# Where two attention heads' transposed rows come from, and which engine splits them, ahead of the attention loop

**Profile.** One profiled execution on the slowest core, in us unless ns is written; L12 is line 12 of the kernel. 1 busy time (PEld: TensorE's weight loads), 2 busy tenths in 40 slices (PEclk: granted clock), 3 DMA queues, 4 the chain that ended last, 5 costly groups with the idle time before them and its releaser, 6 DMA issues.

```text
span 919.9 us, 12335 instructions
## 1 busy us (share of the span) xinstructions
PE 811.0 (88%) x4631; PEld 349.3 (38%) x4631; DVE 759.2 (83%) x991; ACT 613.5 (67%) x1170; POOL 192.1 (21%) x163
## 2 busy tenths in 40 slices
PE   3698999999999999999999999999999987988022
PEld 2254333333333333333333333333333323865011
DVE  4588798988989898989898989989898721968887
ACT  2033777776877777777777777877777896502065
POOL 2044604092316350000000000000000001602354
PEclk9597999999999999999999999999999998988555
DMA  9994114222241505050505132241500000000002
GB/s 259 298 259 148 62 22 50 37 35 42 30 59 12 71 1 71 2 69 2 69 8 64 26 46 43 30 58 13 71 1 2 2 1 1 1 0 1 0 0 92
DMA packets 16006, 47.36 MB, mean 51 GB/s; under 512 B 4283, under 2 KB 10955, under 8 KB 11467
## 3 DMA queue, kind: packets, MB, share of 16 engines
q1 hardware_dynamic: 15659, 46.51, 26.3%
q10 hardware_dynamic: 288, 0.07, 0.0%
HBM read 33.98 MB, written 10.49 MB: 48 GB/s over the span
## 4 chain that ended last, share of the span: by engine, by line
PE 76%; DVE 14%; ACT 4%; issue 2%; SPq 2%; DMA 1%; POOL 1%; DVEq 0%; ACTq 0%
PE ps L440 28%; PE ps L429 28%; PE ps L405 14%; DVE t L1006 5%; PE ps L395 3%; ACT t L683 2%; DVE t L1283 2%; SPq L295 2%; DVE t L1155 1%; DVE t L1088 1%; ACT t L687 1%; POOL t L779 1%; PE ps L521 1%; DMA t<-t 1%; DVE t L1389 1%
## 5 line engine op out<-in xcount | busy, mean ns | idle before, releaser
L1006 DVE TENSOR_REDUCE t<-ps 128x1 f32<-128x1024 f32 x512 | 605.6, 1220 | 88.2 <-PE ps L405 84.9
L683 ACT ACTIVATE t<-ps 128x512 f32<-128x512 f32 x1024 | 532.3, 602 | 150.6 <-PE ps L429 148.8
L429 PE MATMUL ps<-t,t 50*128 50x512 f32 x1024 | 360.7, 446 | 1.4 <-ACT t L683 0.3
L405 PE MATMUL ps<-t,t 48*128 48x512 f32 x1024 | 304.1, 458 | 24.4 <-DVE t L1006 13.1
L429 PEld LDWEIGHTS ps<-t,t 50*128 50x128 f32 x1024 | 164.5, 186 | 311.0 <-ACT t L683 299.0
L440 PE MATMUL ps<-t,t 128*32 128x512 f32 x2048 | 274.3, 608 | 8.2 <-ACT t L683 8.2
L779 POOL TENSOR_TENSOR t<-t,t 128x256 f32<-128x256 f32 (+5 forms) x53 | 68.6, 1307 | 606.1 <-DVE t L1030 571.3
L405 PEld LDWEIGHTS ps<-t,t 48*128 48x128 f32 x1024 | 124.3, 187 | 60.9 <-DVE t L1006 29.0
L779 POOL TENSOR_TENSOR t<-t 128x512 f32<-128x512 f32 (+4 forms) x52 | 86.9, 1674 | 51.5 <-DVE t L1155 44.4
L440 PEld LDWEIGHTS ps<-t,t 128*32 128x32 f32 x2048 | 40.4, 108 | 77.5 <-ACT t L683 40.7
L620 PE MATMUL ps<-t,t 128*128 128x128 bf16 x32 | 4.1, 310 | 40.7 <-ACT t L756 40.7
(11 more groups left out here) (184 smaller groups left out, 396.8 us busy)
## 6 DMA issues: line engine op xcount, KB each, us to landing
t<-k_parts SPq DMA_DIRECT2D x90, 128.0 KB, 6.6
t<-q_parts SPq DMA_DIRECT2D x90, 128.0 KB, 8.2
q_parts<-t SPq DMA_DIRECT2D x4, 1024.0 KB, 8.0
k_parts<-t SPq DMA_DIRECT2D x4, 1024.0 KB, 9.3
t<-x SPq DMA_DIRECT2D x4, 512.0 KB, 11.1
layer_out<-t SPq DMA_DIRECT2D x7, 256.0 KB, 2.5
t<-tab_fwd SPq DMA_DIRECT2D x1, 1728.0 KB, 7.3
t<-ctxT SPq DMA_DIRECT2D x1, 1601.0 KB, 11.6
```

The lines of the kernel that those rows point to most:

```text
L405: last = pe.matmul(mx_ps[slot][:, n, :], q_ring[b][r, tile * P:(tile + 1) * P], k_ring[b][r, k0:k0 + CHUNK], start=True, stop=True)
L429: pe.matmul(ex_bank(4 * n + c, left), k_ring[b][r, j * P:(j + 1) * P], q_ring[b][r, c * CHUNK:(c + 1) * CHUNK], start=True, stop=True).the ...
L683: act.activation(probs[4 * (n % 2) + r][:, :], ex_bank(4 * n + r, left), ACT.Exp).then_inc(S("probs_ready"), 1)
L1006: dve.tensor_reduce(mx[:, g // UNITS % 2, g % UNITS, half:half + 1], mx_ps[slot], AX.XY, ALU.max).then_inc(S("mx_free"), 1)
```

**Old kernel.**

| | before |
|---|---|
| device time, median of 3 runs (us) | 925.15 (920.37 to 931.59) |
| the profiled execution, device time (us) | 921.48 |
| its span in the profile (us) | 919.9 |
| TensorE (PE) busy | 811.0 us, 88% |
| VectorE (DVE) busy | 759.2 us, 83% |
| ScalarE (ACT) busy | 613.5 us, 67% |
| GpSimd (POOL) busy | 192.1 us, 21% |

**Task.**

```python
x = inputs.reshape(B, T, NUM_HEADS, HEAD_DIM).transpose(0, 2, 1, 3)
q = x * rotation_params[None, :, None, :]
k = x * entangle_params[None, :, None, :]
v = x
scale = 1.0 / np.sqrt(HEAD_DIM).astype(np.float32)
attn_scores = jnp.einsum('bhid,bhjd->bhij', q, k) * scale
attn_weights = jax.nn.softmax(attn_scores, axis=-1)
out = jnp.einsum('bhij,bhjd->bhid', attn_weights, v)
...
x = _layernorm(x + _L0_attn_ref(x, rotation_params, entangle_params), axis=-1)
x = _layernorm(x + _L0_xattn_ref(x, ctx_1024, ctx_1024, ...), axis=-1)
x = _layernorm(x + _L0_ffn_ref(x, weight_q, weight_scale, bias), axis=-1)
```

**Patch.** Two heads' rows (the first and the second) are loaded from the transposed input in DRAM straight to their 48 partitions, three times each and at both groups, with ones in the partitions between. ScalarE writes the high parts into the ring with one scale per partition, and VectorE subtracts with another scale per partition, so that every partition ends as a high or a low part in place; for the first head by halves, for the second among the first head's maxima (tiles 9 and 12). The columns of scales are made from a small table and the parameters. The products of the weights, which stood ahead of the maxima, are spread over steps 3 to 8 of the 42, the context's products start at step 12 instead of 4, and the first tile's scores stand before the last two steps. The parts of the other heads are made by ScalarE (high) and Pool (low, by a scaling and a subtraction), and sent to DRAM behind the loading of x. The rest of the diff takes away the unused outer loop and renames; it is left out here, as are longer stretches of removed lines, which stand in the kernel above.

```diff
-    xT = sb(O_Y, [P, CT, L])
-    O_FULL, O_HIGH = (O_SP, O_FR), (O_SP + 16 * KB, O_P)
-    full = [[sb(O_FULL[c] + 8 * KB * n, [P, L]) for n in range(2)] for c in range(CT)]
-    high_r = [[sb(O_HIGH[c] + 8 * KB * n, [P, L], F32R) for n in range(2)] for c in range(CT)]
+    xT = sb(O_FR, [P, CT, L])
+    high_r = [[sb(at + 8 * KB * n, [P, L], F32R) for n in range(2)] for at in (O_SP, O_T1)]
     high = [[t[:, :].bitcast(F32) for t in ts] for ts in high_r]
+    low = [sb(O_SP + 16 * KB + 8 * KB * n, [P, L]) for n in range(2)]
+    raws = sb(O_P, [P, RAW_HEADS, L])
+    raw = [raws[0:RAW_ROWS, h, :] for h in range(RAW_HEADS)]
...
+        def raw_rows(h, r, name):
+            x3 = A["xT"][h * DH:(h + 1) * DH, r].unsqueeze(0).broadcast_to([3, DH, r.stop - r.start])
+            for at in (0, GROUP):
+                sp.dma_start(raws[at:at + ROWS, h, r], x3).then_inc(S(name), 16)
+        raw_rows(0, slice(0, HALF), "raw0_in0")
+        ones = A["tab_ones"].unsqueeze(1)
+        sp.dma_start(raws[ROWS:GROUP, :, :], ones.broadcast_to([DH, RAW_HEADS, L])).then_inc(S("pads_in"), 16)
+        sp.dma_start(raws[GROUP + ROWS:RAW_ROWS, :, :], ones.broadcast_to([KROWS - ROWS, RAW_HEADS, L]))\
+          .then_inc(S("pads_in"), 16)
+        raw_rows(0, slice(HALF, L), "raw0_in1")
         sp.dma_start(weights[:, :, :], A["weights"].rearrange("(g p) n -> p g n", p=P)).then_inc(S("weights_in"), 16)
+        raw_rows(1, slice(0, L), "raw1_in")
         sp.dma_start(ctxT[:, :, :], A["ctxT"].rearrange("(c p) t -> p c t", p=P)).then_inc(S("ctx_in"), 16)
-        sp.dma_start(xT[:, 1, :], A["xT"][P:2 * P, :]).then_inc(S("xT_in2"), 16)
+        for c in range(CT):
+            sp.dma_start(xT[:, c, :], A["xT"][c * P:(c + 1) * P, :]).then_inc(S(f"xT_in{c}"), 16)
         x_v = A["x"].rearrange("(n p) c -> p n c", p=P)
...
+        for i in range(4):
+            sp.dma_start(x_sb[:, 4 * i:4 * i + 4, :], x_v[:, 4 * i:4 * i + 4, :]).then_inc(S("x_in"), 16)
...
         def send_parts(c):
-            for m, tiles in enumerate((high[c], full[c])):
+            sp.wait_ge(S("high_ready"), 2 * c + 2)
+            for m, tiles in enumerate((high[c], low)):
+                if m:
+                    sp.wait_ge(S("low_ready"), 2 * c + 2)
                 sp.dma_start(qs[m, c * P:(c + 1) * P, :], tiles[0][:, :]).then_inc(parts_out[c], 16)
                 sp.dma_start(ks[m, c * P:(c + 1) * P, :], tiles[1][:, :]).then_inc(parts_out[c], 16)
         send_parts(0)
-        for i in range(4):
-            sp.dma_start(x_sb[:, 4 * i:4 * i + 4, :], x_v[:, 4 * i:4 * i + 4, :]).then_inc(S("x_in"), 16)
+        rows(sp, 0, 2 * (UNITS + 1) + 1)
+        sp.wait_ge(S("k_ones"), 1)
         sp.wait_ge(parts_out[0], 64)
-        sp.wait_ge(S("k_ones"), 2)
-        load(sp, 1, 1)
         load(sp, 2, 2)
-        sp.wait_ge(S("low_late"), 2)
         send_parts(1)
-        rows(sp, 0, 2 * (UNITS + 1) + 1)
-        sp.wait_ge(parts_out[1], 64)
...
         sp.wait_ge(S("kv_ps"), NCT)
         sp.wait_ge(S("csum_ready"), CT)
+        sp.wait_ge(parts_out[1], 64)
         sp.dma_start(tab_fwd[:, :, :, :], A["tab_fwd"]).then_inc(S("tabs_in"), 16)
         sp.dma_start(tab_inv[:, :, :, :], A["tab_inv"]).then_inc(S("tabs_in"), 16)
...
+        def fold(n):
+            if n == 0:
+                pe.wait_ge(S("weights_in"), 16)
+                pe.wait_ge(S("cols_in"), 16)
+            c = n % CT
+            if n < 8:
+                e, half = n // 4, n // 2 % 2
+                wl, wr = ((wkT, wqT), (wvT, wo))[half]
+                pe.matmul(ps[:, 4 + e, half * D:(half + 1) * D], wl[:, c, e * P:(e + 1) * P], wr[:, c, :],
+                          start=(c == 0), stop=(c == CT - 1))
+            elif n < 12:
+                half = n // 2 % 2
+                bl, wr = ((bkc, wqT), (bvc, wo))[half]
                 pe.matmul(ps[0:1, 7, half * D:(half + 1) * D], bl[:, c:c + 1], wr[:, c, :],
                           start=(c == 0), stop=(c == CT - 1))
-        for e in range(CT):
-            for c in range(CT):
+            elif n < 16:
+                e = n // 2 % 2
                 pe.matmul(ps[:, 6, e:e + 1], wkT[:, c, e * P:(e + 1) * P], bqc[:, c:c + 1],
                           start=(c == 0), stop=(c == CT - 1))
-        for c in range(CT):
-            last = pe.matmul(ps[0:1, 6, 4:5], bkc[:, c:c + 1], bqc[:, c:c + 1], start=(c == 0), stop=(c == CT - 1))
-        last.then_inc(S("fold_ps"), 1)
+            else:
+                last = pe.matmul(ps[0:1, 6, 4:5], bkc[:, c:c + 1], bqc[:, c:c + 1],
+                                 start=(c == 0), stop=(c == CT - 1))
+                if c == CT - 1:
+                    last.then_inc(S("fold_ps"), 1)
...
-        done, FIRST = 0, 4
+        done, FIRST = 0, 12
         use = 0
         for step in range(2 * AHEAD):
             g, half = step // 2, step % 2
             if step == 0:
-                pe.wait_ge(S("first_loaded"), 16 * 12)
+                pe.wait_ge(S("first_parts"), 2)
+            elif step == 1:
+                pe.wait_ge(S("first_parts"), 3)
+            elif step == UNITS:
+                pe.wait_ge(S("first_parts"), 4)
             if g == UNITS and half == 0:
-                pe.wait_ge(kq_loaded[1], 16 * LOADS)
+                pe.wait_ge(S("second_parts"), 2)
             if g == UNITS + 1 and half == 0:
                 pe.wait_ge(S("consts_in"), 32)
                 turn_maxima(0, use, use % 2)
                 use += 1
             maxima(g // UNITS, half, g % UNITS, use, use % 2)
             use += 1
+            if 3 <= step < 9:
+                for n in range(3 * (step - 3), 3 * (step - 3) + 3):
+                    fold(n)
             while step >= FIRST and done < 4 * NCT and done * (2 * UNITS + 2 - FIRST) < (step + 1 - FIRST) * 4 * NCT:
                 context(done)
                 done += 1
-        pe.wait_ge(S("fold_sb"), 6)
-        pe.wait_ge(S("kv_sb"), NCT)
+            if step == 2 * AHEAD - 3:
+                pe.wait_ge(S("fold_sb"), 6)
+                pe.wait_ge(S("kv_sb"), NCT)
+                for c in range(EX_RING):
+                    scores(0, c)
+            elif step == 2 * AHEAD - 2:
+                scores(0, 3)
         pe.wait_ge(S("v_set"), RING)
-        pe.wait_ge(S("k_ones"), 2)
-
...
+        act.dma_start(row_cols[:, :], A["tab_rows"]).then_inc(S("head_cols_in"), 16)
+        act.wait_ge(S("head_cols_set"), 1)
+        for h in range(RAW_HEADS):
+            for at in (0, GROUP):
+                act.dma_start(head_cols[at:at + ROWS, h, :],
+                              A["cols"][h * DH:(h + 1) * DH, :].unsqueeze(0).broadcast_to([3, DH, 5 * CT]))\
+                   .then_inc(S("head_cols_in"), 16)
         act.dma_start(cols[:, :], A["cols"]).then_inc(S("cols_in"), 16)
         act.dma_start(ident[:, :], A["tab_ident"]).then_inc(S("consts_in"), 16)
...
+        act.wait_ge(S("coef_ready"), 4)
+        act.wait_ge(S("pads_in"), 32)
         for n in range(4):
-            take_high(n)
+            r = slice(n // 2 * HALF, n // 2 * HALF + HALF)
+            act.wait_ge(S(f"raw0_in{n // 2}"), 32)
+            ring, m = ((k_ring, 2), (q_ring, 0))[n % 2]
+            act.activation(ring[0][0:RAW_ROWS, r], raw[0][:, r], ACT.Copy,
+                           scale=coef[0:RAW_ROWS, m, 0:1]).then_inc(S("first_high"), 1)
+        act.wait_ge(S("raw1_in"), 32)
+        for ring, m in ((k_ring, 2), (q_ring, 0)):
+            act.activation(ring[1][0:RAW_ROWS, :], raw[1], ACT.Copy,
+                           scale=coef[0:RAW_ROWS, m, 1:2]).then_inc(S("second_high"), 1)
+        def take_high(c):
+            act.wait_ge(S(f"xT_in{c}"), 16)
+            act.wait_ge(S("rotq_ready"), 1)
+            for kq, by in enumerate((rotq, entc)):
+                act.activation(high_r[c][kq][:, :], xT[:, c, :], ACT.Copy, scale=by[:, c:c + 1])\
+                   .then_inc(S("high_ready"), 1)
...
             if t == 3:
-                take_high(4)
-                take_high(5)
+                take_high(0)
...
+        take_high(1)
+        act.wait_ge(S("second_parts"), 2)
...
-        for b in (1, 2):
-            pool.memset(k_ring[b][:, :].bitcast(F32), 1.0).then_inc(S("k_ones"), 1)
-        pool.wait_ge(S("full_ready"), 6)
+        pool.memset(k_ring[2][:, :].bitcast(F32), 1.0).then_inc(S("k_ones"), 1)
         for b in range(RING):
             pool.memset(v_ring[b][:, :, 16:17], 1.0)
             pool.memset(v_ring[b][:, :, 17:32], 0.0).then_inc(S("v_set"), 1)
-        for n in (4, 5):
-            kq, c, r = PIECES[n]
-            pool.wait_ge(S("high_ready"), n + 1)
-            tt(full[c][kq][:, r], full[c][kq][:, r], high[c][kq][:, r], ALU.subtract).then_inc(S("low_late"), 1)
+        def scaled_twice(o, a, by):
+            return pool.tensor_scalar(o, a, by, 1.0, ALU.mult, ALU.mult)
+        def take_low(c):
+            pool.wait_ge(S(f"xT_in{c}"), 16)
+            pool.wait_ge(S("rotq_ready"), 1)
+            if c:
```

(204 more changed lines are left out.)

95 lines of the change are left out of this document (21 added, 74 removed).

**Effect.** Run time went up by 0.84%.

The changed kernel takes 931.24 us (median of 5 runs, 930.14 to 934.32) against 923.38 for the kernel before, run beside it (925.15 when it was first timed): a ratio of 1.0084, 95% interval 1.0047 to 1.0121. It is slower by 0.8%, where 8.5 us less had been forecast. The profiled execution has a span of 929.6 us, against 919.9; that of the kernel before was among its faster ones, so the spans lie a little further apart than the medians.

What follows compares the result with a forecast made beforehand. TensorE nearly fills the unchanged attention loop, so its start sets the end. First maxima at 12 and summed steps ending near 82.5 put values near 84.5 instead of 92.97, 8.5 us gained: 916.5 us, between 910 and 923.

Steps and rivals of the forecast that it cites:

- The attention loop passes a shift of its start on to the end: Long attention loop: TensorE nearly full and unchanged, so a change ahead moves the end as much as the loop's start.
- The forecast's sum for the 42 half-tiles of maxima: Ahead of the attention loop: first maxima at 12, maxima ending near 82.5, values starting near 84.5 us.
- the six steps with the weights' products: Steps 3 to 8 of the maxima, now holding the weight products (8.9 us in all): 12 us.
- the three bare steps behind them: Three steps of maxima after the weight products, at 1.2 us each.
- the first three steps and the last eight: Steps 0 to 2, with the extra subtraction, end at 16.5 us; the last eight take 1.2 us each, bound by VectorE.
- the 22 steps with the context's products and VectorE's two subtractions: 22 steps holding all 52 context products, 38.5 us, plus 2 us charged as stalls for the second head's subtractions.
- I estimate the first maxima at 12: Start of the maxima: rows straight from DRAM, columns landed, scaling and subtraction done by 12 us, 18 us earlier than before.
- two subtractions on VectorE at 2.3 us, 2 us of stalls: Second head's subtractions among the maxima: about 2.3 us each on VectorE, of which 2 us charged as stalls.
- The rival that was named: Pool's low-part passes running past 115 us stall the loop some 18 us, ending at 935; slower by over 1% given 0.08.

**Why the prediction was wrong.**

The forecast was 916.5 us, 8.5 us faster than the 925.15 of the kernel before; the change measured 931.24 us, a ratio to the kernel before of 1.0084. Every ratio below is to that kernel, run beside the other one on the same chip.

**What held.** The attention loop passes a shift of its start on to the end: the loop began 9.2 us later (102.17 against 92.97 us) and the span grew by 9.7, and in the kernel before, the changed kernel and its eleven variants the time from the loop's start to the end lay between 824.4 and 829.8 us. The forecast's sum for the 42 half-tiles of maxima put 72.5 us (its terms add up to 72.2) between the first maxima and the loop's first value products; the changed kernel took 76.3. Of its terms, the six steps with the weights' products took 11.8 us (12 in the sum) and the three bare steps behind them 3.2 (3.6); the first three steps and the last eight, with the first tile's scores, were 3.2 us shorter than summed. Only the 22 steps with the context's products and VectorE's two subtractions were longer, 48.4 us against 40.5. With both causes below removed (each row's repetition in turn, and the subtractions earlier), these steps took 40.6 us, the whole 68.1 (14.1 to 82.2), and the kernel 911.5 us (ratio 0.9842). That the 22 steps then meet the sum so closely is partly luck: TensorE's granted clock was 0.50 between 32 and 38 us, which the sum left out, while most of these steps took about 1.64 us where the sum had 1.76.

**The step that failed first: "I estimate the first maxima at 12".** The forecast had the rows come straight from DRAM, the small columns of scales land, and one scaling and one subtraction follow. The first maxima began at 25.9, 13.9 of the 17.7 us by which the loop's start was late against the forecast (102.2 against 84.5). The slow loads are the main cause of the slowdown. The forecast took the landing of the columns from no row, and the second head's rows and the context's load, for which the context's products wait, do not stand in its sum at all. The rows and the columns of scales are loaded by transfers whose source is 16 rows repeated three times, block by block. Between 14 and 18 us, with little else in flight, the DMA engines were busy for a share of 0.19, three of 16, at 70 GB/s; the columns, issued by 4.8 us, landed at 21.2, the second head's rows at 39.7, and what was queued behind them came late as well (the context's load was issued at 18.5 us, after SyncE, which issues these loads, had spent 12.7 us on issuing the second head's rows). With the same number of transfers and the same bytes, but each row repeated three times in turn, the share was 0.93, the columns landed at 9.6, the second head's rows at 18.9, the first maxima began at 14.3 (so 12 was still 2.3 us too early) and the kernel took 918.4 us (ratio 0.9915). With transfers of 16 partitions each it took 917.9 us (0.9939). So the slow transfers cost the program about 13 us (0.0145 of the time, known to about 0.004).

The Trainium skill states this in "DMA: Bandwidth & Descriptors", section "Why a DMA increments its semaphore by 16 and not by 1": a transfer is split over the largest number of engines, up to 16, that divides the slowest dimension of both its sides. By that rule 48 partitions from a source of 3 x 16 rows get three engines and from 16 x 3 rows all sixteen, and the measured shares, 0.19 and 0.93, agree.

**Why mending the columns alone was not enough.** Loading only the columns by transfers of 16 partitions gained nothing (ratio 1.0081), though the first maxima then began at 19.9 us: ScalarE waited until 40.2 for the second head's rows before it copied the weights' products. With those copies put ahead of that wait as well, the context's products waited until 44.2 us for the context itself, which stands behind the same rows in the queue (ratio 1.0034). Of these, only the rows' own transfers release all three waits: with them alone in parts of 16 partitions the columns landed at 10.3 us and the ratio was 0.9955.

**The second term that was mis-sized: two subtractions on VectorE at 2.3 us, 2 us of stalls.** They make the second head's low parts. The second of them took 5.3 us. It fell on one of Pool's subtractions and ended 2.2 us after Pool's did. Meanwhile TensorE ran out of work, and its granted clock fell to 0.50 from 75 to 85 us; two context products that take 1.06 us then took 2.0. With the two subtractions moved from tiles 9 and 12 to tiles 6 and 8, before Pool's first subtraction, and nothing else changed, each took 2.3 us and the kernel 925.4 us, a ratio of 1.0012. By the ratios the collision cost 6.5 us (0.0072, known to about 0.004). Each of the two engines' rates had been read from its own row; that they exclude each other was left out, though the change put both to work in one stretch. With Pool's passes held back instead until VectorE had finished both, the loop also started earlier, by 5.4 us, but a cast of 0.17 us then waited 2.1 and 1.2 us, each time to the end of one of Pool's later passes, and the ratio was 1.0068.

The Trainium skill has the rule in "SBUF — State Buffer", section "Who interferes with whom": a VectorE instruction with two inputs in SBUF and a GpSimd instruction that reads SBUF exclude each other, and the second to start waits for the whole of the first. The rows agree: VectorE's 2.3 us became 5.3 behind Pool, and Pool's 4.5 became 5.7 behind VectorE.

**The rival that was named.** The forecast's way to be slower was Pool's passes ending so late that the second head's maxima wait behind the tables of the transforms in the queue. That didn't happen: the tables were issued at 118.3 us, the second head's row of maxima at 136.8, and TensorE was busy for 9.42 to 10 us of each 10 between 100 and 160. The time ended on the forecast's other side for a reason that was not on the list.

**What stays open.** TensorE's granted clock still falls near 34 us (0.66 to 0.71 between 30 and 40) in the fastest kernels. Spreading the weights' products over nine steps in place of six left it at 0.68, and the kernel at 914.4 us against 912.4 without; but it filled the bare steps with short products only, so that longer work there would keep the clock up was not tested. And holding Pool back lost most of its gain after the loop had begun; the two long casts are a part of that, and the rest was not traced.

**What to carry to other kernels.**

When a load repeats its source, look at the order of the repetition and at the DMA share of the stretch: repeating blocks and repeating rows move the same bytes, and here one of them ran on three engines and made everything queued behind it late. When a change hands work to VectorE and Pool in the same stretch, check which of their instructions read SBUF together, and set them apart in time; here a pause of 3 us on VectorE cost about twice that, and TensorE's clock stood at half for the 10 us behind it. If repairing one late arrival gains nothing, look for the next wait on the same queue before the theory is dropped.

**What the runs showed of the hardware.**

Changing nothing but the order of a repetition in the source of the loads raised the DMA engines' share from 0.19 to 0.93 and the rate from 70 to 177 GB/s between 14 and 18 us (by then a later load was in flight), and brought the second head's rows in at 18.9 us in place of 39.7. The issue of two of these transfers held SyncE for 12.67 us in the one order and 1.22 in the other. Columns of 40 bytes a row in a second queue were held up by the rows of the first: with the rows mended and the columns' transfers left as they were, the columns landed at 10.3 us in place of 21.2. A cast of 128x16 elements on VectorE, 0.17 us alone, took 2.1 us beside a pass of Pool over 128x2048 and ended with it.
